# Row sums of four heads in one call, with tiles of 32 columns, in the attention half of a layer

### What does this kernel compute?

```python
def _L0_attn_ref(x, Wq, Wk, Wv, Wo):
    ...
    q = q * cos + _rotate_half(q) * sin
    k = k * cos + _rotate_half(k) * sin
    attn = jnp.einsum('bhqd,bhkd->bhqk', q, k) / math.sqrt(HD)
    ...
    attn = attn + slopes[None, :, None, None] * rel[None, None, :, :]
    attn = jax.nn.softmax(attn, axis=-1)
    out = jnp.einsum('bhqk,bhkd->bhqd', attn, v)
    out = out.transpose(0, 2, 1, 3).reshape(b, l, H * HD)
    return out @ Wo
```

### Which lines change?

Row sums of all four heads of a step are taken in one call, each head in a tile of 32 columns of bank_d. Ln, Exp and the two refinement operations run once for the four heads. ScalarE then copies the refined bank to both halves of `inverse`, and VectorE copies four blocks of 32 rows so that each head's inverse fills its 64 rows. The two products of a step follow each other. On VectorE refinement (unit 2), copies (unit 3) and products (unit 4) of the step before stand in front of the maximum of their unit. GpSimd sums the four heads in a buffer twice as large. The output projection moves one unit later, in groups 0 and 2 the weighted values of unit 6 are no longer held back, and the last projection takes two of its four pairs in front of the last row sums. The row maxima and their negation use rows 96 to 127.

```diff
+    MAX_ROW = 96
...
-    cos, sin, ident, ones = kept.cos, kept.sin, kept.ident, sb("ones", [P, HD])
+    cos, sin, ident, ones = kept.cos, kept.sin, kept.ident, sb("ones", [P, 32])
...
-    nmh, nml = sb("nmh", [P, P], F32R), sb("nml", [P, P], F32R)
+    nmh, nml = k1[MAX_ROW:P, 0, 0:P], k1[MAX_ROW:P, 1, 0:P]
     p = sb("p", [P, TT, 2, L])
-    psum = sb("psum", [P, 2, L])
-    outs = sb("outs", [P, 4, L])
-    rden, o_raw, o = outs[:, 0], outs[:, 1], outs[:, 2:4]
+    psum = sb("psum", [P, G, L])
+    inverse, o = psum[:, 2:4], sb("o", [P, 3, L])
+    rden = inverse[:, 0]
+    TILE = (0, 64, 32, 96)
+    MOVED = ((0, 0, 32), (0, 64, 96), (1, 32, 0), (1, 96, 64))
     oh, ol = sb("oh", [P, OT, L], F32R), sb("ol", [P, OT, L], F32R)
...
-    HELD = ((2, 3, 6, 7), (1, 2, 4, 5), (2, 3, 6, 7), (1, 2, 5))
+    HELD = ((2, 3, 7), (1, 2, 4, 5), (2, 3, 7), (1, 2, 5))
...
-        def output_lo(r, half, slot):
+        def output_lo(r, raw, slot):
             pool.wait_ge(oh_done, r + 1)
-            pool.tensor_tensor(ol[:, slot], o[:, half], oh[:, slot].bitcast(F32), ALU.subtract).then_inc(ol_done, 1)
+            pool.tensor_tensor(ol[:, slot], o[:, raw], oh[:, slot].bitcast(F32), ALU.subtract).then_inc(ol_done, 1)
...
+            sums = psum[:, 0:2] if u < TT else psum[:, 2:4]
...
-                if past(r, 1):
-                    pool.wait_ge(den_mm, r)
-                pool.tensor_tensor(psum[:], p[:, 0], p[:, 1], ALU.add).then_inc(psum_done, 1)
+                if isinstance(s, int) and s == 0 and u == 1:
+                    pool.wait_ge(w_lo, 1)
+                if past(s, 1):
+                    if u < TT:
+                        pool.wait_ge(den_mm, s)
+                    else:
+                        pool.wait_ge(o_done, 2 * s)
+                pool.tensor_tensor(sums, p[:, 0], p[:, 1], ALU.add).then_inc(psum_done, 1)
...
-                pool.tensor_tensor(psum[:], psum[:], p[:, kt], ALU.add).then_inc(psum_done, 1)
+                pool.tensor_tensor(sums, sums, p[:, kt], ALU.add).then_inc(psum_done, 1)
...
-        def output_raw(r):
-
-            act.wait_ge(pv_mm, TT * (r + 1))
-            if past(r, 1):
-                act.wait_ge(o_done, r)
-            else:
-                act.wait_ge(w_lo, 1)
-            act.activation(o_raw[:], bank_o[:], ACT.Copy).then_inc(raw_done, 1)
-
-        def invert(r):
-
-            act.wait_ge(den_mm, r + 1)
-            if past(r, 1):
-                act.wait_ge(newton_done, r)
-            act.activation(rden[:], bank_d[:], ACT.Ln).then_inc(ln_done, 1)
-            act.wait_ge(ln_done, r + 1)
-            act.activation(rden[:], rden[:], ACT.Exp, scale=-1.0).then_inc(rden_done, 1)
-
-        def output_hi(r, half, slot, b, g):
+        def output_raw(s, g, half):
+
+            act.wait_ge(pv_mm, TT * (2 * s + half + 1))
+            if half and past(s, 1):
+                act.wait_ge(ol_done, 2 * s - 1)
+            if not half and past(s, 2):
+                act.wait_ge(ol_done, 2 * s - 2)
+            act.activation(o[:, raw_slot(g, half)], bank_o[:], ACT.Copy).then_inc(raw_done, 1)
+
+        def invert(s):
+
+            act.wait_ge(den_mm, s + 1)
+            act.activation(rden, bank_d[:], ACT.Ln).then_inc(ln_done, 1)
+            act.wait_ge(ln_done, s + 1)
+            act.activation(rden, rden, ACT.Exp, scale=-1.0).then_inc(rden_done, 1)
+
+        def place_inverse(s):
+
+            act.wait_ge(newton_done, s + 1)
+            for half in range(2):
+                act.activation(inverse[:, half], bank_d[:], ACT.Copy).then_inc(placed_done, 1)
+
+        def output_hi(r, raw, slot, b, g):
             act.wait_ge(o_done, r + 1)
             if g >= 2:
                 act.wait_ge(wo_mm, 2 * TT * b + TT)
             elif past(b, 1):
                 act.wait_ge(wo_mm, 2 * TT * b)
-            act.activation(oh[:, slot], o[:, half], ACT.Copy).then_inc(oh_done, 1)
+            act.activation(oh[:, slot], o[:, raw], ACT.Copy).then_inc(oh_done, 1)
...
-                        output_raw(2 * s - 1)
+                        output_raw(s - 1, g - 1, 1)
+                    if u == 1 and (past(b, 1) or g > 0):
+                        invert(s - 1)
+                    if u == 2 and (past(b, 1) or g > 0):
+                        place_inverse(s - 1)
                     if u == 1 and g == 2 and not is_last(b):
                         keys_hi(b + 1, 0)
                     if u == (2 if g == 2 else 1) and rotates(b, g):
                         queries_hi(s + 2, b + (g + 2) // KV, (g + 2) % KV, 0)
-                    if u == 2 and (past(b, 1) or g > 0):
-                        invert(2 * s - 1)
-                    if u == (3 if g == 2 else 2) and (past(b, 1) or g > 0):
-                        output_hi(2 * s - 2, 0, (2 * g - 2) % OT, *before)
                     if u == 3 and rotates(b, g):
                         queries_hi(s + 2, b + (g + 2) // KV, (g + 2) % KV, 1)
                     if u == 4 and (past(b, 1) or g > 0):
-                        output_hi(2 * s - 1, 1, (2 * g - 1) % OT, *before)
+                        for half in (1, 0):
+                            output_hi(2 * s - 1 - half, raw_slot(g - 1, half), (2 * g - 2 + half) % OT, *before)
                     if u == 4:
-                        output_raw(2 * s)
-                    if u == 6:
-                        invert(2 * s)
...
-        output_raw(2 * STEPS - 1)
-        output_hi(2 * STEPS - 2, 0, OT - 2, B - 1, KV - 1)
-        invert(2 * STEPS - 1)
-        output_hi(2 * STEPS - 1, 1, OT - 1, B - 1, KV - 1)
+        output_raw(STEPS - 1, KV - 1, 1)
+        invert(STEPS - 1)
+        place_inverse(STEPS - 1)
+        for half in (1, 0):
+            output_hi(2 * STEPS - 1 - half, raw_slot(KV - 1, half), OT - 2 + half, B - 1, KV - 1)
...
-            dve.tensor_reduce(mx[:, parity, 2 * i:2 * i + 2], bank[:], axis=AX.X, op=ALU.max).then_inc(max_done, 1)
+            dve.tensor_reduce(mx[:, parity, MAX_ROW + 2 * i:MAX_ROW + 2 * i + 2], bank[:], axis=AX.X, op=ALU.max).then_inc(max_done, 1)
...
-            dve.tensor_scalar(nmh[:], bank_d[:, 0:P], -1.0, None, ALU.mult).then_inc(neg_hi, 1)
+            dve.tensor_scalar(nmh, bank_d[MAX_ROW:P, 0:P], -1.0, None, ALU.mult).then_inc(neg_hi, 1)
             dve.wait_ge(neg_hi, f + 1)
-            dve.scalar_tensor_tensor(out=nml[:], in0=bank_d[:, 0:P], scalar=-1.0, in1=nmh[:].bitcast(F32),
+            dve.scalar_tensor_tensor(out=nml, in0=bank_d[MAX_ROW:P, 0:P], scalar=-1.0, in1=nmh.bitcast(F32),
...
-        def normalize(r, half):
-
-            dve.wait_ge(rden_done, r + 1)
-            dve.tensor_tensor(bank_d[:], bank_d[:], rden[:], ALU.mult).then_inc(first_done, 1)
-            dve.wait_ge(first_done, r + 1)
-            dve.scalar_tensor_tensor(out=bank_d[:], in0=bank_d[:], scalar=-2.0, in1=rden[:], op0=ALU.add,
+        def newton(s):
+
+            dve.wait_ge(rden_done, s + 1)
+            dve.tensor_tensor(bank_d[:], bank_d[:], rden, ALU.mult).then_inc(first_done, 1)
+            dve.wait_ge(first_done, s + 1)
+            dve.scalar_tensor_tensor(out=bank_d[:], in0=bank_d[:], scalar=-2.0, in1=rden, op0=ALU.add,
                                      op1=ALU.mult).then_inc(newton_done, 1)
-            dve.wait_ge(newton_done, r + 1)
-            dve.wait_ge(raw_done, r + 1)
-            if past(r, 2):
-                dve.wait_ge(ol_done, r - 1)
-            dve.scalar_tensor_tensor(out=o[:, half], in0=bank_d[:], scalar=-1.0, in1=o_raw[:], op0=ALU.mult,
-                                     op1=ALU.mult).then_inc(o_done, 1)
+
+        def spread(s):
+
+            dve.wait_ge(placed_done, 2 * (s + 1))
+            for half, src, at in MOVED:
+                dve.tensor_copy(inverse[at:at + 32, half], bank_d[src:src + 32, :]).then_inc(moved_done, 1)
+
+        def normalize(s, g):
+
+            dve.wait_ge(moved_done, 4 * (s + 1))
+            for half in (1, 0):
+                raw = o[:, raw_slot(g, half)]
+                dve.wait_ge(raw_done, 2 * s + half + 1)
+                dve.scalar_tensor_tensor(out=raw, in0=inverse[:, half], scalar=-1.0, in1=raw, op0=ALU.mult,
+                                         op1=ALU.mult).then_inc(o_done, 1)
...
-                if g in (2, 3):
+                if g == 3:
...
+                    if g % 2 == 1 and u < TT:
+                        add_part(g, u)
+                    if u == 2 and (past(b, 1) or g > 0):
+                        newton(s - 1)
+                    if u == 3 and (past(b, 1) or g > 0):
+                        spread(s - 1)
+                    if u == 4 and (past(b, 1) or g > 0):
+                        normalize(s - 1, g - 1)
                     if u == 5 and not (is_last(b) and g == KV - 1):
                         negate(s + 1)
                     if (m := max_unit(b, g, u)):
                         maxima(*m)
-                    if g % 2 == 1 and u < 3:
-                        add_part(g, u + 1)
                     n = u - (1 if g == 2 else 0)
```

(141 more changed lines are left out.)

### Where does the old version spend its time?

The page is one execution under the profiler, slowest core; times in us unless marked ns, Lnnn a source line. Parts: engine busy times, 40 slices in busy tenths (PEclk is TensorE's granted clock), DMA queues, the critical chain, the costliest instruction groups (busy, mean ns, idle before and its releaser), DMA issues.

```text
span 1141.2 us, 17895 instructions
## 1 busy us (share of the span) xinstructions
PE 1083.3 (95%) x5456; PEld 716.6 (63%) x5456; DVE 833.5 (73%) x1249; ACT 557.7 (49%) x816; POOL 744.9 (65%) x405
## 2 busy tenths in 40 slices
PE   3889998799999999999999999999999999999997
PEld 3889996545656565656565656565656666566554
DVE  7999985678777776777677776777677777767642
ACT  4746543345454545444544454445444545454553
POOL 3466635367766776677667766676667666867765
PEclk8999998699999999999999999999999999999998
DMA  5533236654445544554455436543654274516400
GB/s 198 187 109 115 89 111 148 139 139 98 98 105 147 116 89 103 147 116 97 98 133 124 107 82 149 121 102 75 156 120 111 56 175 104 126 44 145 101 2 19
DMA packets 86427, 128.37 MB, mean 112 GB/s; under 512 B 27498, under 2 KB 45420, under 8 KB 85872
## 3 DMA queue, kind: packets, MB, share of 16 engines
q1 hardware_dynamic: 86240, 126.81, 45.7%
q10 hardware_dynamic: 144, 1.05, 0.3%
HBM read 22.43 MB, written 16.78 MB: 34 GB/s over the span
## 4 chain that ended last, share of the span: by engine, by line
PE 76%; DVE 4%; issue 2%; DMA 1%; POOL 1%; ACT 0%; SPq 0%; DVEq 0%; POOLq 0%
PE a_bank_o L1346 20%; PE a_bank_s L1332 12%; PE a_bank_m L1307 10%; PE a_bank_s L1333 10%; PE a_bank_f L1270 8%; PE a_bank_f L89 7%; PE a_bank_d L1357 5%; PE a_bank_f L1258 2%; DVE kept_work L1117 1%; DVE a_mx L1140 1%; DVE kept_work L1132 1%; DMA a_q<-kept_qs 1%; POOL a_psum L956 0%; PE a_bank_m L1280 0%; PE a_bank_s L1280 0%
## 5 line engine op out<-in xcount | busy, mean ns | idle before, releaser
L1140 DVE TENSOR_REDUCE a_mx<-a_bank_m 128x2 f32<-128x1024 f32 x251 | 306.3, 1220 | 222.2 <-PE a_bank_m L1307 222.2
L1062 ACT ACTIVATE a_p<-a_bank_s 128x1024 f32<-128x1024 f32 x256 | 262.5, 1025 | 352.0 <-PE a_bank_s L1333 351.3
L956 POOL TENSOR_TENSOR a_psum<-a_psum,a_p 128x1024 f32<-128x1024 f32 x128 | 308.5, 2410 | 28.4 <-ACT a_p L1062 22.7
L952 POOL TENSOR_TENSOR a_psum<-a_p 128x1024 f32<-128x1024 f32 x64 | 157.2, 2456 | 243.3 <-PE a_bank_d L1357 129.9
L1346 PE MATMUL a_bank_o<-a_p,a_v 128*64 128x512 f32 x1024 | 250.7, 605 | 0.1
L1332 PE MATMUL a_bank_s<-a_q,a_k 68*128 68x512 f32 x512 | 219.2, 428 | 2.6 <-DVE a_mx L1140 1.4
L1333 PE MATMUL a_bank_s<-a_q,a_k 128*128 128x512 f32 x512 | 204.2, 399 | 0.0
L1332 PEld LDWEIGHTS a_bank_s<-a_q,a_k 68*128 68x128 f32 x512 | 97.4, 190 | 134.5 <-issue 85.4
L1307 PE MATMUL a_bank_m<-a_k,a_q 66*128 66x512 f32 x502 | 166.4, 413 | 16.0 <-DVE a_mx L1140 14.7
L1346 PEld LDWEIGHTS a_bank_o<-a_p,a_v 128*64 128x64 f32 x1024 | 63.4, 136 | 120.0 <-issue 116.9
L1307 PEld LDWEIGHTS a_bank_m<-a_k,a_q 66*128 66x128 f32 x502 | 91.0, 193 | 48.3 <-DVE a_mx L1140 25.9
(11 more groups left out here) (194 smaller groups left out, 1658.9 us busy)
## 6 DMA issues: line engine op xcount, KB each, us to landing
a_q<-kept_qs SPq DMA_DIRECT2D x128, 256.0 KB, 4.4
kept_work<-kept_qs SPq DMA_DIRECT2D x128, 128.0 KB, 2.3
a_q<-kept_qs SPq DMA_DIRECT2D x128, 128.0 KB, 2.3
a_k<-kept_work SPq DMA_DIRECT2D x96, 128.0 KB, 4.0
kept_xT<-scratch_xt SPq DMA_DIRECT2D x8, 1024.0 KB, 5.1
kept_qs<-in_x SPq DMA_DIRECT2D x8, 512.0 KB, 4.1
scratch_xt<-xTh SPq DMA_DIRECT2D x8, 512.0 KB, 4.5
scratch_xt<-xTl SPq DMA_DIRECT2D x8, 512.0 KB, 5.2
```

Source lines behind the costliest of these rows:

```text
L952: pool.tensor_tensor(psum[:], p[:, 0], p[:, 1], ALU.add).then_inc(psum_done, 1)
L956: pool.tensor_tensor(psum[:], psum[:], p[:, kt], ALU.add).then_inc(psum_done, 1)
L1062: act.activation(p[:, kt], bank_s[:], ACT.Exp).then_inc(exp_done, 1)
L1140: dve.tensor_reduce(mx[:, parity, 2 * i:2 * i + 2], bank[:], axis=AX.X, op=ALU.max).then_inc(max_done, 1)
```

### How fast was the old version?

| | TensorE | VectorE | ScalarE | GpSimd |
|---|---|---|---|---|
| busy in the whole span of 1141.2 us | 1083.3 us, 95% | 833.5 us, 73% | 557.7 us, 49% | 744.9 us, 65% |
| busy in 500 to 800 us (300 us) | 295.02 us | 220.85 us | 147.45 us | 210.44 us |

### What happened to the run time?

The edit cost 3.5% of the run time.

The changed kernel takes 1184.22 us (median of 4 runs, 1183.57 to 1184.62) against 1142.95 us for the kernel before on the same chip: ratio 1.0348, 95% interval 1.0317 to 1.0379. The profiled execution took 1183.57 us, its span is 1181.7 us, and the mean granted TensorE clock fell from 0.978 to 0.962.

A forecast was written before the change was run, and what follows sets the result against it. The prediction took TensorE to bound the attention half; 1143 - 28 (row sums) + 6 (tile shapes) + 4 (stalls) + 5 (tail) = 1130 us, taken as 1127 because some added costs may hide; range 1114 to 1143.

The forecast's parts named there:

- what is taken off TensorE should come off the time: Attention half: TensorE bounds it, so time saved there, about 28 us of row sums, should shorten the kernel.
- 4 us for stalls in front of a maximum: Four VectorE copies, 2.4 us, stand before one maximum; TensorE may wait for it, 4 us in all.
- TensorE waiting only 10 us: Between 300 and 1100 us TensorE waits 10 us in all, always for VectorE's maximum before the maxima product.
- priced them from averages: Four VectorE copies of 32 rows per step, estimated at 0.6 us each from a profile row.
- VectorE's load: Per step VectorE loses two 0.69 us refinements, gains four 0.6 us copies: 1 us more, mostly in idle time.
- Four tiles of 32 columns side by side: Row sums on TensorE: if four tiles run side by side, one call for four heads costs 1.0 to 1.2 us.
- 28 us over eight batches, as forecast: Row-sum calls on TensorE: one call for four heads removes about 0.9 us a step, 28 us in all.
- 2.4 us of records passed in 1.03 us: Old row-sum call: four records of 0.61 us pass in 1.03 us, so two tiles already run side by side.
- The tail: Behind the last row sums: two ScalarE copies (1.2 us), four VectorE copies (2.4), a GpSimd subtraction (1.28); 5 us more.
- Changes of tile shape: TensorE: three shapes instead of two, and one more weighted-values group every other step, take back 6 us.

### Why was the prediction wrong: copies on VectorE, a wait in one place, and the clock behind it?

The forecast was 1127 us, faster; the kernel took 1184.2 us, against 1143 before.

**The main cause** is the four copies of 32 rows by which VectorE spreads the inverses in front of a maximum, above all in group 2, the third of a batch's four groups of heads. With these copies cut from 512 to 8 columns in group 2 alone the kernel took 1154.2 us; cut in all groups, 1145.8 us. So their length costs 38 us, 30 of them in one group of four.

**How 2.84 us of copies cost more than their wait.** In group 2 VectorE also has a rotation sum that lasts 2.64 us there, and TensorE waited 2.98 us for the maximum behind both (1.66 us before the change, when a key sum of 1.78 us stood there). Behind that wait the granted clock fell to 0.50, and twelve records of weighted values took 5.39 us in place of 2.8. In five batches, the 8 us behind this wait had a mean clock of 0.60, 0.79, 0.59, 0.79 and 0.58, which is 2.6 us lost in a batch; at the same place the kernel before shows 1.00. All waits above 0.8 us together went from 1.7 to 5.0 us a batch. The two together, 5.9 us, are close to the 5.5 us that a batch takes less with the copies cut in all groups. Adding 1.77 us of copies in this place to the kernel before alone made it 1170.8 us: a wait of 3.57 us, a clock of 0.50 soon behind it, and 3.5 us more a batch.

**The step that failed** is "what is taken off TensorE should come off the time", with 4 us for stalls in front of a maximum: 38 us stood in their place, and the lower clock had no term in the sum. The forecast did see TensorE waiting only 10 us, but that is a sum over 800 us. Locally, in group 2, VectorE was already late by 1.66 us every batch. The forecast saw that the copies stand in front of a maximum and still priced them from averages. After the change TensorE's waits for maxima were 32.7 us, and the lower clock came on top.

**The place in front of the maximum** was not shown to be the main fault. With copies and products moved behind their maxima the kernel still took 1178.2 us: the 2.98 us wait went, and waits of 1.86 us (for ScalarE, itself held up by the products) and 1.41 us (for a later maximum) came. The copies alone behind the maximum were not tried.

**VectorE's load, forecast at 1 us more per step,** was too low: its busy time rose from 833.5 to 905.7 us, 2.3 us for each of 32 steps. A copy took 0.69 us, not 0.6, and the products, which read PSUM and took 0.69 us before, took 1.15 us with both operands in SBUF. Reading the bank in PSUM instead brought them to 0.68 us and the time, with copies already cut, from 1145.8 to 1141.4 us. The rotation sum shows the same: begun at 640.78 us, during an addition of GpSimd that ended at 642.87 us, it lasted 2.64 us, where alone it takes 0.68. The Trainium skill, page SBUF — State Buffer, section "SBUF: two separate sides", says that VectorE with two SBUF inputs and a GpSimd operation that reads SBUF take a shared port pair as an exclusive lock for a whole instruction. The trace agrees: the long ones have two SBUF operands, and those with one in PSUM stay at 0.68 us.

**Four tiles of 32 columns side by side**, as the forecast took them, held: eight records for four heads took 1.06 us. From the start of a row-sum call to the start of what follows, the calls gave 3.5 us a batch, 28 us over eight batches, as forecast. That 2.4 us of records passed in 1.03 us before the change was a thin ground for it, as untiled records overlap too: scores of 0.40 us start 0.23 us apart. The Trainium skill, page TensorEngine Tiling (Array Packing), section "Key Properties", says that tiles work independently and that a change of tiling mode drains the engine. On the first the trace agrees with 1.06 us; the second fits the first score behind a tiled group, 0.50 us against 0.40.

**The tail, forecast to be 5 us longer,** was: from the start of the last row sums to the end of the span 13.9 us became 18.7 us. The parts were partly luck: the copies of ScalarE and VectorE took 3.9 us there, not 3.6; the last row sums took 1.07 us, where they had taken 1.98 at the lower clock; and the projection behind, at a clock of 0.51, took 1.8 us more.

**Changes of tile shape, forecast at 6 us,** were put too low. Even with the copies cut in all groups, a batch took only 0.6 us less than before, though the row sums gave 3.5. In the trace the rest is spread: weighted values 0.9 us, scores 0.8, maxima 0.7, transposes of the maxima 0.3, projections 0.2. The two traces give an estimate of the shapes' part (a tiled group is one of weighted values or row sums, in tiles of 64 or 32 columns). Four records of weighted values take 1.01 us from start to start in front of a score and 0.91 in front of a row-sum call of their own shape; twelve take 2.73 us in front of a score, so such a group costs some 0.15 us beyond 0.215 us for each record; a score takes 0.34 us behind a tiled group and 0.23 otherwise; a pair of maxima products 0.56 us in front of one and 0.47 otherwise. A batch now has 19 groups of weighted values, all with another shape behind them, where it had 17, and 13 of them with another shape behind. That accounts for most of the weighted values' 0.9 us, 0.2 of the scores and 0.2 of the maxima: up to 1.3 us a batch, 10 us in all. At least 1.5 us a batch stay open. Holding one more unit of weighted values back, to have two fewer such groups, took 1163.4 us, as ScalarE then held up the scores and the lower clock came too.

### What carries over to other kernels?

Before giving an engine that is idle on the average more work, look in the timeline at the very place where it goes: which wait of the bounding engine already ends on it there, and how late it is. A saving of 1 us a step on TensorE does not pay for 2.8 us of copies in front of a result that TensorE waits for once in each batch, and a wait there can cost more than its length, since the records behind it may run at the lower clock. Here, moving the work behind the result shifted the wait, and making it shorter took it away.

### What did the runs show of the hardware that was not expected?

- A copy of 32 rows by 512 columns from PSUM takes 0.69 us on VectorE, the same as an operation on 128 rows; one of 32 rows by 256 columns takes 0.44 us (four in 1.77 us).
- Waits of TensorE of 1.66 us in the kernel before were followed by a granted clock of 1.00; those of 2.98 and 3.57 us were followed by stretches at 0.50. In between it went both ways: of seven waits of 1.86 to 2.06 us with copies and products behind the maximum, five were followed by 1.00 and two by a stretch at 0.50.
- The lower clock also came behind short waits close together: with one more unit of weighted values held back, a wait of about 0.6 us and one of 0.8 us stood 2 us apart in six batches, and in four of them the clock fell to 0.50 behind the second.
- VectorE's product of two SBUF operands lasted from 0.68 to 2.87 us in one kernel, and 0.68 to 0.69 us with one operand in PSUM.
